# Score products of two head groups issued in turn on the two row halves of the array, two score banks in one step

### What is the reference?

```python
def local_attention(q, k, v):            # 64 tokens of a window see 128 keys
    bq = q.reshape(b, h, nw, w, d)
    bk2, bv2 = (look(bk), look(bv))      # window before, own window
    sim = jnp.einsum('bhwie,bhwje->bhwij', bq, bk2) * QK_SCALE
    sim = jnp.where(mask, -jnp.finfo(sim.dtype).max, sim)
    attn = jax.nn.softmax(sim, -1)
    out = jnp.einsum('bhwij,bhwje->bhwie', attn, bv2)
```

### What was edited?

TensorE's part of step S acts only at even c and then fills both banks: the two mask products first, then for each of four head pairs the lower-window products of the even and the odd head, then their upper-window products. It waits for both banks to be free, where before it waited for one. The steps of odd c do nothing on TensorE. ORDER, and what VectorE and ScalarE do and in which order, are as before.

```diff
-                if kind == "S":
-                    pe.wait_ge(qk_ready.sem, qk_ready.at(u, 2 * (c // 2) + 2))
+                if kind == "S" and c % 2 == 0:
+                    pe.wait_ge(qk_ready.sem, qk_ready.at(u, c + 2))
                     if past:
-                        pe.wait_ge(*bank_free(i, past))
-                    out = sc[:, slot, :]
+                        pe.wait_ge(*bank_free(i, ((past[0][0], past[0][1], past[0][2] + 1), past[1])))
                     first = ts == 0
-                    pe.matmul(out, v.ident16[:], bcast(v.mask16[:, 0:1, :] if first else v.mask16[:, 1:2, :], (P, 4, P)),
-                              start=True, stop=False, skip_group_check=True)
+                    for e in range(2):
+                        pe.matmul(sc[:, e, :], v.ident16[:], bcast(v.mask16[:, 0:1, :] if first else v.mask16[:, 1:2, :], (P, 4, P)),
+                                  start=True, stop=False, skip_group_check=True)
                     for n in range(4):
-                        h = head(c, n)
-                        r = slice(DH * (h % 2), DH * (h % 2) + DH)
-                        q, kc, kp = v.qT[r, h // 2, :], v.kT[r, t % 2, h // 2, :], v.kT[r, 1 - t % 2, h // 2, :]
                         o = n * P
-                        if not first:
-                            pe.matmul(sc[0:W, slot, o + W:o + P], q[:, 0:W], kp[:, W:P], start=False, stop=False, skip_group_check=True)
-                        pe.matmul(sc[0:W, slot, o:o + W], q[:, 0:W], kc[:, 0:W], start=False, stop=False, skip_group_check=True)
-                        mm = pe.matmul(sc[W:P, slot, o:o + P], q[:, W:P], kc, start=False, stop=(n == 3), skip_group_check=True)
-                    mm.then_inc(s_full.sem, 1)
+                        for lower in ((True, False)):
+                            for e in range(2):
+                                h = head(c + e, n)
+                                r = slice(DH * (h % 2), DH * (h % 2) + DH)
+                                q, kc, kp = v.qT[r, h // 2, :], v.kT[r, t % 2, h // 2, :], v.kT[r, 1 - t % 2, h // 2, :]
+                                if not lower:
+                                    mm = pe.matmul(sc[W:P, e, o:o + P], q[:, W:P], kc, start=False, stop=(n == 3), skip_group_check=True)
+                                    if n == 3:
+                                        mm.then_inc(s_full.sem, 1)
+                                else:
+                                    if not first:
+                                        pe.matmul(sc[0:W, e, o + W:o + P], q[:, 0:W], kp[:, W:P], start=False, stop=False, skip_group_check=True)
+                                    pe.matmul(sc[0:W, e, o:o + W], q[:, 0:W], kc[:, 0:W], start=False, stop=False, skip_group_check=True)
```

### Where does the old version spend its time?

One profiled execution on the slowest core, in us unless ns is written; L12 is line 12 of the kernel. 1 busy time (PEld: TensorE's weight loads), 2 busy tenths in 40 slices (PEclk: granted clock), 3 DMA queues, 4 the chain that ended last, 5 costly groups with the idle time before them and its releaser, 6 DMA issues. The chain is left out here.

```text
span 4530.6 us, 75498 instructions
## 1 busy us (share of the span) xinstructions
PE 3826.9 (84%) x25504; PEld 2465.9 (54%) x25504; DVE 2420.9 (53%) x3608; ACT 2175.5 (48%) x5937; POOL 1493.9 (33%) x1426
## 2 busy tenths in 40 slices
PE   3565789988988988988988988988988888898997
PEld 1232655555555556555556556556556556556554
DVE  6655655555545555545545545545545545555542
ACT  2223655455445555445455545445545545545542
POOL 5500433233323333323323323323324323333320
PEclk6676788989989989988989988989999999989988
DMA  8600000001000001000001000001000001000000
GB/s 285 204 9 33 1 1 1 2 1 57 1 29 1 2 1 57 1 29 1 2 1 57 6 24 2 2 1 57 19 11 2 2 16 43 29 1 1 1 1 38
DMA packets 37885, 117.37 MB, mean 26 GB/s; under 512 B 4165, under 2 KB 15745, under 8 KB 29313
## 3 DMA queue, kind: packets, MB, share of 16 engines
q1 hardware_dynamic: 37504, 112.16, 7.2%
HBM read 76.50 MB, written 35.65 MB: 25 GB/s over the span
## 5 line engine op out<-in xcount | busy, mean ns | idle before, releaser
L831 POOL TENSOR_TENSOR qk<-raw,table 128x512 f32<-128x512 f32 x384 | 553.9, 1442 | 2025.1 <-ACT raw L981 2025.1
L870 PE MATMUL pj<-wqkv,xs 128*128 128x512 f32 x3456 | 993.6, 428 | 6.1 <-POOL xs L821 6.1
L1014 ACT ACTIVATE probs<-sc,nb,rn 128x128 f32<-128x128 f32 x1536 | 680.9, 454 | 545.7 <-DVE nb L1084 545.7
L870 PEld LDWEIGHTS pj<-wqkv,xs 128*128 128x128 f32 x3456 | 654.8, 200 | 191.1 <-issue 39.9
L835 POOL TENSOR_TENSOR qk<-qk,rot_b 128x512 f32<-128x512 f32 x384 | 489.1, 1274 | 182.4 <-DVE rot_b L1068 181.7
L1081 DVE TENSOR_REDUCE mx<-sc 128x4 f32<-128x512 f32 x384 | 261.8, 682 | 510.9 <-PE sc L899 510.9
L1068 DVE TENSOR_TENSOR rot_b<-raw,table 128x256 f32<-128x256 f32 x384 | 523.1, 1362 | 0.0
L955 PE MATMUL pj<-xc,ffw 128*128 128x512 f32 (+1 forms) x1152 | 513.0, 597 | 3.7 <-DVE xc L1111 3.7
L1067 DVE TENSOR_TENSOR rot_b<-raw,table 128x256 f32<-128x256 f32 x384 | 275.3, 717 | 425.8 <-ACT raw L981 424.3
L899 PE MATMUL sc<-kT,qT 64*64 64x128 f32 x3072 | 489.0, 304 | 0.0
L906 PE MATMUL tr<-ident,probs 128*128 128x128 f32 x1536 | 285.4, 316 | 205.0 <-ACT probs L1014 204.0
(11 more groups left out here) (167 smaller groups left out, 6420.0 us busy)
## 6 DMA issues: line engine op xcount, KB each, us to landing
parts<-wqkv SPq DMA_DIRECT2D x30, 1024.0 KB, 4.9
wqkv<-parts SPq DMA_DIRECT2D x30, 1024.0 KB, 4.9
ffw<-in_Wqkv SPq DMA_DIRECT2D x36, 512.0 KB, 5.7
ffw<-in_W SPq DMA_DIRECT2D x12, 682.0 KB
ffw<-in_Wo SPq DMA_DIRECT2D x6, 1024.0 KB
ffw<-in_W SPq DMA_DIRECT2D x6, 640.0 KB
x<-in_xT SPq DMA_DIRECT2D x2, 1024.0 KB, 6.4
kept<-x SPq DMA_DIRECT2D x8, 256.0 KB, 2.1
```

Source lines behind the costliest of these rows:

```text
L831: pool.tensor_tensor(q3, v.raw[:, c % 2, :].rearrange("p (h d) -> p h d", h=8), bcast(cos, (P, 8, DH)), ALU.mult).then_inc(cos_ready.sem, 1)
L870: mm = pe.matmul(pj[slot][:], v.xs[:, t % 2, xp, k, :], v.wqkv[:, c, wp, k, :], start=(n == 0 and k == 0), stop=(n == 2 and k == KC - 1))
L1014: e = act.activation(v.probs[:, c % 2, n * P:(n + 1) * P], sc[:, slot, n * P:(n + 1) * P], ACT.Exp, bias=v.nb[:, c % 2, n:n + 1], scale=v. ...
```

### How fast was the old version?

| | before |
|---|---|
| time, median of 3 runs | 4534.74 us (4522.69 to 4544.06) |
| span of the profiled execution | 4530.6 us |
| TensorE busy | 3826.9 us (84%) |
| VectorE busy | 2420.9 us (53%) |
| ScalarE busy | 2175.5 us (48%) |
| GpSimd busy | 1493.9 us (33%) |
| TensorE waiting at L906 (V) for the exponentials | 204.0 us, 73 times |
| TensorE waiting at L917 (A) for the division | 123.3 us, 25 times |

### Faster or slower?

Run time went up by 2.3%.

| | before | after |
|---|---|---|
| time, median | 4528.72 us (4 runs) | 4633.97 us (4 runs, 4624.61 to 4635.02) |
| ratio | | 1.0228, 95% interval 1.0205 to 1.025 |
| span of the profiled execution | 4530.6 us | 4622.6 us |

A forecast was written before the change was run, and what follows sets the result against it. The prediction took TensorE, busy 84% of the span, as the bound. Tile losses and gains summed to 3.4 us per row, 82 us over 24 rows, less a little, giving 4610 us, 8 times in 10 between 4540 and 4710.

The forecast's parts named there:

- The saving on TensorE: Each joined pair of score steps: 1.9 us instead of 2.9 us, 1.0 us less; at most 190 us over 192 pairs.
- Where the loss sits: First tile loses 3.9 us per row waiting for the second step's exponentials; second tile's 1.8 us stall eats its saving; fourth loses 1.3 us.
- all stand behind that moment: First tile: third score step, attention product and two projections, 5 us, wait for the second step's exponentials to end; 3.9 us lost per row.
- the lower clock behind the stall: First tile: TensorE work behind the stall runs at the lower clock; included in the 3.9 us lost per row.
- The sum: All four tiles together: 3.4 us more per row, 82 us over 24 rows, less a little where waits elsewhere shrink.
- The way to the other side: Full quadrant overlap, 1.55 us a pair, first-tile stall made up under the output product: 4465 us; faster by over 0.5%: 0.12.

### Why was the prediction right in the time and wrong in the mechanism?

**The main cause.** The change joined the score steps on TensorE alone, while VectorE and ScalarE kept their order. In the first tile of each row the third score step therefore could not be filled until the exponentials of the second had emptied its bank, and those come late, behind three projections. What costs time is the round trip that this makes: exponentials of one step, then scores on TensorE, then the maximum on VectorE, then the next exponentials. It put 4.2 us between the exponentials of the second and the third step in each of 24 rows, where there had been nothing: 101 us in the profiled execution, with 105 us measured in all. That the two agree so closely is partly chance. The first tile grew by 6.8 us, of which 1.0 us lies before the gap and 1.5 us behind it, and the other three tiles gave 2.2 us back in sum. At least 1.3 us of the gap is the clock, by estimate: behind the stall of 9.9 us TensorE was granted 0.50 of full speed, and from the first mask to the maximum the third step took 3.06 us, where the same takes 1.80 us at a granted clock of 1.00. Two runs show the cause from both sides. With that wait alone added to the kernel before, and nothing joined, the kernel took 4657.69 us (ratio 1.0284), with a gap of 3.8 us. With the second pair of the first tile alone taken apart again, the changed kernel took 4497.39 us instead of 4633.97 us, and the first tile 39.8 us instead of 45.2 us.

**The saving on TensorE: right, and larger than forecast.** The prediction estimated 1.9 us for a joined pair against 2.9 us for two steps. It took 1.71 us against 2.86 us (medians), and TensorE's busy time fell by 9.3 us per row of 8 pairs. The trace has the products of even and odd heads starting within 0.02 us of each other. By the Trainium skill, TensorEngine Tiling (Array Packing), Key Properties, tiles of the array work independently, in weight loads and in products; the trace agrees. In sum none of the saving reached the end of the kernel, as idle time grew by 14.0 us per row. The Trainium skill, TensorEngine Tiling (Array Packing), PSUM Bottleneck, says that tiling speeds up TensorE and not the emptying of PSUM, and that the latter may become the limit. Here it was the order in which the banks are emptied that became it.

**Where the loss sits: right.** The forecast named the joined step of the first tile waiting for the second step's exponentials, with a smaller stall in the second tile and a loss in the fourth. The stalls were 9.9 us there, 1.95 us in the second tile (1.8 forecast) and 3.3 us in the fourth.

**Why it costs: wrong.** The failed step is the sentence that the third score step, an attention product and two projections, 5 us at full clock, "all stand behind that moment". When, in the changed kernel, TensorE ran the product and the two projections ahead of the wait, the stall fell from 9.9 to 6.4 us as that reasoning wants, and nothing was won: 4645.85 us, against 4633.97 us. TensorE has spare time in that tile, 4 us of it even in the kernel before. The chain of softmax steps over VectorE and ScalarE had none at this point, where the third step's exponentials followed the second's without a gap. The prediction did name the lower clock behind the stall, which is there, but it charged it to TensorE's work. It followed the softmax chain only up to the stall, not from the stall to its next work.

**The sum: the right sign and nearly the right size, from terms that missed in both directions.** The first tile was forecast at +3.9 us and came to +6.8 us, with the gap alone at 4.2 us. The second tile was forecast at 0 and won 2.5 us; in it the attention product that waits for the division waited 2.9 us instead of 4.9. The third was to win 1.8 us and won 0.3, because there the transposes of the third step wait for exponentials anyway, for 5.7 us where it was 3.4 us. The fourth came to +0.6 us instead of +1.3 us. Per row it was 4.6 us instead of 3.4 us. That 4610 us came so near 4634 us is thus in part luck: the first tile was 2.9 us too low, the second tile 2.5 us too high, the third 1.5 us too low and the fourth 0.7 us too high.

**The way to the other side: half true.** The prediction's case for a faster kernel, 4465 us, wanted full overlap at 1.55 us a pair, which nearly came (1.71 us), and the stall's time made up under the output product. That did not come: behind its long stall in the first tile (9.9 us, and 4.0 us before) TensorE waited another 3.0 us, at an attention product and at the transposes of q and k, against 1.0 us before.

**What the change needed.** With VectorE and ScalarE taking the second softmax step of every tile directly behind the first, nothing else altered, the same joined steps with the same waits gave 4426.18 us, a ratio of 0.9763 (0.9738 to 0.9787) to the kernel before. TensorE then waited for exponentials before a score step once in the whole kernel, for 0.6 us: with the softmax of both banks done early, the wait cost next to nothing. How much of the gain the new order would give without the joined steps was not measured.

**What stays open.** The gap on TensorE between the last instruction of a row's steps and the first of the next is 2.9 us before and 4.1 us after, 1.2 us per row or 29 us in all, part of the fourth tile's change. Behind it the granted clock in the first 2 us of a row fell from 0.90 to 0.59, and the second step's exponentials end 1.0 us later in the first tile. The joined step is not needed for that: with the wait alone added and nothing joined they ended 1.3 us later, at a granted clock of 0.57. No run isolated the gap or the clock behind it.

### What carries over to other kernels?

Joining two steps on one engine joins their waits, so the order of every engine that frees the buffers has to be looked at with it; with the frees late this one lost 2.3%, and the joined kernel with the frees early was 2.4% faster than the kernel before. A long stall on the engine that looks like the bottleneck is not the cost by itself: follow the engine it waits for to that engine's next work and see whether a gap opens there. Filling a stall with other work is a cheap test of this, for if the time does not move, the time is lost elsewhere.

### What did the runs show of the hardware that was not expected?

- Four 64x64 quadrants ran nearly for free beside two: 48 score instructions in 1.18 us, 24 in 1.12 us. The products start in groups of four within 0.04 us: 2525.50, 2525.52, 2525.53 and 2525.54.
- Products do not start in the order of the program across quadrants. In the kernel before, an upper-window product (L899) started at 2501.34, and the own-window product that stands before it (L898) at 2501.50; they use different column halves.
- Two score steps joined but with their products in series took 2.41 us instead of 2.86 us apart (medians). They have one change from a 128x128 mask to 64x64 products and back instead of two. No run separated that from the masks standing back to back, or from the odd heads' first products starting while the even heads' last ones run, so the price of one change is not shown. The Trainium skill, TensorEngine Tiling (Array Packing), Key Properties, states that a change of tiling mode drains the array. The 0.45 us fit that.
- The wait at the loop's end varied between kernels from 2.7 us (with the second softmax step directly behind the first) to 4.1 us (the change), with the same products there. In the kernel before, the profile puts 14 of 21 of these waits down to ScalarE's copy of k and 5 to nothing that it shows; with the change it puts 19 of 21 down to nothing that it shows. The Trainium skill, Runtime: NRT & Kernel Launch, Instruction fetch mechanics, says that a taken branch can stall an engine for the fetch of its target. No run here shows whether that is what varied.
